# Transposing attention probabilities two units at a time, in row halves, in a fused transformer kernel

**Trace summary.** One profiled execution on the slowest core, in us unless ns is written; L12 is line 12 of the kernel. 1 busy time (PEld: TensorE's weight loads), 2 busy tenths in 40 slices (PEclk: granted clock), 3 DMA queues, 4 the chain that ended last, 5 costly groups with the idle time before them and its releaser, 6 DMA issues.

```text
span 1527.4 us, 37392 instructions
## 1 busy us (share of the span) xinstructions
PE 1480.1 (97%) x13829; PEld 1274.3 (83%) x13829; DVE 911.9 (60%) x2450; ACT 1013.2 (66%) x2958; POOL 844.3 (55%) x1401
## 2 busy tenths in 40 slices
PE   8999999999999999999999999999999998899998
PEld 7888778888889898878888888978888887777778
DVE  7566554555557655654445556654445558867774
ACT  7667676667661655767666773466666679888871
POOL 3665357676553544546666745156666755744431
PEclk9999999999999999999999999999999999999999
DMA  6223210001110200210010111110010121011000
GB/s 208 77 89 122 64 33 19 19 19 46 44 47 32 88 2 8 77 50 19 23 33 20 44 60 45 42 57 19 21 35 19 37 73 35 18 35 35 19 2 25
DMA packets 41619, 67.27 MB, mean 44 GB/s; under 512 B 8352, under 2 KB 16352, under 8 KB 41440
## 3 DMA queue, kind: packets, MB, share of 16 engines
q1 hardware_dynamic: 40848, 64.71, 13.4%
q10 hardware_dynamic: 592, 0.17, 0.0%
HBM read 59.33 MB, written 5.54 MB: 42 GB/s over the span
## 4 chain that ended last, share of the span: by engine, by line
PE 84%; ACT 5%; DVE 4%; POOL 3%; issue 3%; DMA 0%; DVEq 0%; SPq 0%; ACTq 0%; POOLq 0%
PE pG L1370 50%; PE pO L1370 13%; PE pG L1591 11%; PE pS L1370 10%; ACT P L1779 1%; DVE KF L1933 1%; PE pG L1652 1%; DVE nmax L1915 1%; POOL W L2073 1%; POOL P L2062 1%; DVE W L1863 0%; DVE full L1998 0%; POOL hT_lo L2153 0%; ACT QF_hi L1723 0%; ACT V L1765 0%
## 5 line engine op out<-in xcount | busy, mean ns | idle before, releaser
L2062 POOL TENSOR_SCALAR P<-P,rinv 112x375 f32<-112x375 f32 (+1 forms) x640 | 328.1, 525 | 235.0 <-DVE rinv L1939 234.6
L1779 ACT ACTIVATE P<-pS,nmax 112x375 f32<-112x375 f32 (+1 forms) x640 | 307.9, 495 | 100.9 <-DVE nmax L1915 100.9
L1370 PE MATMUL pG<-hT_hi,W 128*128 128x224 f32 (+2 forms) x1312 | 296.9, 305 | 5.4 <-POOL hT_lo L2153 2.0
L1792 ACT ACTIVATE PT<-pG 125x336 f32<-125x336 f32 (+1 forms) x448 | 197.1, 472 | 74.9 <-PE pG L1591 73.8
L1370 PEld LDWEIGHTS pG<-hT_hi,W 128*128 128x128 f32 x1312 | 221.1, 191 | 20.1 <-ACT whole_f L1727 4.0
L1915 DVE TENSOR_REDUCE nmax<-pS 112x1 f32<-112x375 f32 (+1 forms) x448 | 227.4, 548 | 6.9 <-PE pS L1370 5.3
L1370 PE MATMUL pG<-src,W 128*128 128x376 f32 (+1 forms) x956 | 220.3, 353 | 0.5 <-ACT whole_f L1727 0.2
L1591 PE MATMUL pG<-ident,P 112*126 112x112 f32 (+1 forms) x1472 | 209.3, 265 | 9.9 <-POOL P L2062 2.6
L1591 PEld LDWEIGHTS pG<-ident,P 112*126 112x126 f32 (+1 forms) x1472 | 153.9, 138 | 48.5 <-ACT PT L1792 8.9
L1370 PE MATMUL pG<-hT_lo,W 128*128 128x224 f32 (+2 forms) x656 | 194.2, 296 | 0.0
L1370 PEld LDWEIGHTS pG<-src,W 128*128 128x128 f32 (+1 forms) x956 | 158.0, 188 | 28.8 <-issue 25.1
(11 more groups left out here) (155 smaller groups left out, 2882.5 us busy)
## 6 DMA issues: line engine op xcount, KB each, us to landing
wraw<-wts SPq DMA_DIRECT2D x110, 256.0 KB, 2.5
src<-ctx_split SPq DMA_DIRECT2D x64, 282.0 KB, 3.1
ctx_split<-hid_lo_t SPq DMA_DIRECT2D x8, 564.0 KB, 3.6
whole_f<-wts SPq DMA_DIRECT2D x14, 256.0 KB, 6.2
V<-ctxT SPq DMA_DIRECT2D x8, 376.0 KB, 4.2
src_half<-ctx_split SPq DMA_DIRECT2D x21, 94.0 KB, 3.2
bo_b<-bo SPq DMA_DIRECT2D x10, 128.0 KB, 3.2
wraw<-wts SPq DMA_DIRECT2D x8, 64.0 KB
```

The lines of the kernel that those rows point to most:

```text
L1370: return nc.tensor.matmul(o, l, r, start=first, stop=last)
L1779: ins = act.activation(o, pS[U % 4][0:T, i * n:(i + 1) * n], ACT.Exp, bias=nmax[:, r, i:i + 1], accum_out=rsum[:, r, i:i + 1])
L1792: act.activation(o[0:sh.krows, 0:n], g[0:sh.krows, 0:n], ACT.Copy).then_inc(pt_ready, 1)
L2062: ins = pool.tensor_scalar(o, o, rinv[:, r, i:i + 1], st.nscale, ALU.mult, ALU.mult)
```

**Starting point.**

| | before |
|---|---|
| time, median of 3 runs | 1531.4 us (1530.03 to 1531.72) |
| profiled execution | 1529.37 us, span 1527.4 us, granted TensorE clock 1.0 |
| TensorE matmul busy (PE) | 1480.1 us, 97% of the span |
| TensorE weight load busy (PEld) | 1274.3 us, 83% |
| ScalarE busy (ACT) | 1013.2 us, 66% |
| VectorE busy (DVE) | 911.9 us, 60% |
| GpSimd busy (POOL) | 844.3 us, 55% |
| chain of waits, TensorE's share | 84% |

**Computes.**

```python
q = (xq @ Wq).reshape(B, N, HEADS, D_HEAD)
k = (xc @ Wk).reshape(B, S, HEADS, D_HEAD)
v = (xc @ Wv).reshape(B, S, HEADS, D_HEAD)
scores = jnp.einsum('bnhd,bshd->bhns', q, k) * scale
attn = jax.nn.softmax(scores, axis=-1)
out = jnp.einsum('bhns,bshd->bnhd', attn, v).reshape(B, N, HEADS * D_HEAD)
return out @ Wo + bo
```

**Change tried.** In the large stages the transposes of two neighbouring units become one step (`turn`), except for the last six units of the last batch of stages 1, 3 and 4. Every block is transposed as two halves of the 112 query rows: rows 0 to 63 into one PSUM bank, rows 64 to 111 into another. In cross-attention the first step of a set goes through the `pG` banks right behind the scores of the next set, the second one through two of the `pS` banks near the end of the window; in self-attention nearly every step is of the second sort. ScalarE copies the bank of rows 0 to 63 out for both units at once, VectorE that of rows 64 to 111. The scores of a set are issued by pairs of units, and a pair takes whichever two `pS` banks are next in turn, shared with the transposes. The instructions that TensorE runs before its first real work are other ones too.

```diff
+def one_by_one(s, b, u):
+    return STAGES[s].small or s in (1, 3, 4) and b == B - 1 and u >= 10
...
+def turned_in_ring(e):
+    if STAGES[e.s].self_ and e.kind == "turn":
+        return (e.b, e.i) == (B - 1, 1)
+    return e.kind == "trans" or e.kind == "turn" and e.i % 2 == 0
...
+def sets_of(s, b, i):
+    return [Ev("set", s, b, i, m) for m in range(len(SHAPES[s].beside(i)))]
...
+def score_banks(pe):
+    bank_of, before, owner, pairs = {}, {}, [None] * 4, 0
+    for e in pe:
+        if e.kind == "set":
+            us = [unit_no(e.s, e.b, u) for u in half_set(e)]
+            if STAGES[e.s].small:
+                places = [(U, U % 4) for U in us]
+            else:
+                places = [(U, 2 * (pairs % 2) + j) for j, U in enumerate(us)]
+                pairs += 1
+            places = [(U, ("unit", U), n) for U, n in places]
+        elif e.kind == "turn" and not turned_in_ring(e):
+            places = [(e, ("turn", e), 2 * (pairs % 2) + e.m)]
+            pairs += e.m
+        else:
+            continue
+        before[e] = [owner[n] for _, _, n in places]
+        for key, use, n in places:
+            bank_of[key], owner[n] = n, use
+    return bank_of, before
...
+        singles = [e for e in scored if e.kind == "trans"]
+        behind = [e for e in scored if e.kind == "turn" and turned_in_ring(e)]
+        at_end = [e for e in scored if e.kind == "turn" and not turned_in_ring(e)]
         if d.s == 5 and d.b < 3:
-            order += [held.pop(0), d]
+            order += [held.pop(0)] + sets_of(*d[1:4])
         else:
-            order.append(d)
+            order += sets_of(*d[1:4]) + behind
             if len(held) > 1:
                 order.append(held.pop(0))
         if n == 0:
...
+                order += early + keys
+                order += [Ev("vp", *o, 1), Ev("v", *o, 0), Ev("v", *o, 1)] + at_end + [joint._replace(m=1)]
             else:
-                order += (between(early, scored[:-1], 0, 1) if scored else early) + keys[:1] + scored[-1:] + keys[1:] + [joint]
+                order += early + keys + at_end + [joint]
         else:
...
+            order += (between(early, singles, 0) if singles else early) + work[len(early):] + at_end
+        scored = []
+        for u in SHAPES[d.s].units(d.i):
+            U = unit_no(d.s, d.b, u)
+            if one_by_one(d.s, d.b, u):
+                scored.append(turn_of(U))
+            elif u % 2 == 0:
+                scored += [turn_of(U, 0), turn_of(U, 1)]
         held.append(Ev("av", d.s, d.b, d.i))
...
+        def turned_pair(e):
+            U, sh = turn_units(e)[0], SHAPES[e.s]
+            n = 2 * sh.G * sh.KT
+            o = PT[0:sh.krows, turned_place(U)[1]:turned_place(U)[1] + n * T].rearrange("p (i t) -> p i t", t=T)
+            w = (64, T - 64)[e.m]
+            return o[:, :, 64 * e.m:64 * e.m + w], turn_bank(e)[0:sh.krows, 0:n * w].rearrange("p (i t) -> p i t", t=w)
+        def turn_bank(e):
+            return pG[work_no[e] % 3] if e in work_no else pS[bank_of[e]]
...
+        def score_banks_free(eng, e):
+            for use, n in filter(None, banks_before[e]):
+                if use == "unit":
+                    bank_read(eng, n)
+                else:
+                    turn_out(eng, n)
...
-            def turn_parts():
-
-                for cols in (64, 96, 125, 126):
-                    for _ in range(3):
-                        nc.tensor.transpose(pO[0:cols, 0:T], ident[0:T, 0:cols], ident[0:T, 0:T])
-                for cols in (64, 96, 125, 126):
-                    for _ in range(3):
-                        mm(pO[0:cols, 0:64], ident[0:T, 0:cols], ident[0:T, 0:64], True, True)
-                words = hid_lo_t[:, 7, 0:128]
-                pe.wait_ge(ident_rounded, 1)
-                for cols in (64, 126, 128):
-                    for _ in range(3):
-                        mm(pO[0:cols, 0:64], words[:, 0:cols], words[:, 0:64], True, True)
-                for cols in (64, 126):
-                    for _ in range(4):
-                        for r in range(2):
-                            rows = slice(64 * r, 64 * r + 64)
-                            nc.tensor.transpose(pS[r][0:cols, 0:64], ident[rows, 0:cols], ident[rows, 64 * r:64 * r + 64])
+            def turn_quarters(n):
+                for _ in range(n):
+                    for r in range(4):
+                        rows = slice(32 * r, 32 * r + 32)
+                        nc.tensor.transpose(pS[r][0:126, 0:32], ident[rows, 0:126], ident[rows, rows], tile_position=(32 * r, 0))
             turn_nothing(pO, 18)
             for e in order["pe"]:
                 s, b = e.s, e.b
                 if e == Ev("qk", 0, 0, 0):
-                    turn_nothing(pO, 4)
-                    turn_parts()
+                    turn_nothing(pO, 28)
+                    turn_quarters(5)
                 if e.kind != "lnt":
                     st, sh = STAGES[s], SHAPES[s]
...
+                elif e.kind == "turn":
+                    if not turned_in_ring(e):
+                        score_banks_free(pe, e)
+                    if e.m == 0:
+                        continue
+                    pe.wait_ge(normed, turn_units(e)[-1] + 1)
+                    n = T if st.self_ else KM + 1
+                    for j, U in enumerate(turn_units(e)):
+                        for i in range(sh.G * sh.KT):
+                            a = j * sh.G * sh.KT + i
+                            for m in range(2):
+                                rows = slice(64 * m, 64 + (T - 64) * m)
+                                w = rows.stop - rows.start
+                                ins = nc.tensor.transpose(turn_bank(e._replace(m=m))[0:n, a * w:(a + 1) * w],
+                                                          probs(U)[0][rows, i * sh.krows:i * sh.krows + n], ident[rows, rows])
+                    ins.then_inc(transposed, 2)
...
-                        wait(pe, pt_ready, unit(e, us[-1]) + 1)
+                        for m in range(1 if one_by_one(s, b, us[-1]) else 2):
+                            f = turn_of(unit(e, us[-1]), m)
+                            if f.kind == "turn":
+                                turn_out(pe, f)
+                            else:
+                                wait(pe, pt_ready, unit(f) + 1)
                         for i in range(sh.G):
...
+                elif e.kind == "turn":
+                    act.wait_ge(transposed, turn_units(e)[-1] + 1)
+                    turned_free(act, e)
+                    o, ps = turned_pair(e)
+                    act.activation(o, ps, ACT.Copy).then_inc(pt_ready, 2)
...
+                elif e.kind == "turn":
+                    dve.wait_ge(transposed, turn_units(e)[-1] + 1)
+                    turned_free(dve, e)
+                    o, ps = turned_pair(e)
+                    dve.tensor_copy(o, ps).then_inc(pt_low, 1)
```

More of the change, by code:

```diff
@@ L153, in set_of, with turn_of, turn_units, half_set @@
     return Ev("av", s, b, u // SHAPES[s].GS)
+def one_by_one(s, b, u):
+    return STAGES[s].small or s in (1, 3, 4) and b == B - 1 and u >= 10
+def turn_of(U, m=0):
+    s, b, u = UNITS[U]
+    return Ev("trans", s, b, u) if one_by_one(s, b, u) else Ev("turn", s, b, u // 2, m)
+def turn_units(e):
+    if e.kind == "trans":
+        return [unit_no(e.s, e.b, e.i)]
+    return [unit_no(e.s, e.b, 2 * e.i + j) for j in range(2)]
+def turned_in_ring(e):
+    if STAGES[e.s].self_ and e.kind == "turn":
+        return (e.b, e.i) == (B - 1, 1)
+    return e.kind == "trans" or e.kind == "turn" and e.i % 2 == 0
+def half_set(e):
+    return SHAPES[e.s].beside(e.i)[e.m]
+def sets_of(s, b, i):
[20 more added lines that the diff above has]
+    return bank_of, before
 def probs_place(U):
@@ L450, in tensor_order @@
             if d.i % 2 and values_joined(*o):
-                order += (between(early, scored, 0) if scored else early) + keys
-                order += [Ev("vp", *o, 1), Ev("v", *o, 0), Ev("v", *o, 1), joint._replace(m=1)]
+                order += early + keys
+                order += [Ev("vp", *o, 1), Ev("v", *o, 0), Ev("v", *o, 1)] + at_end + [joint._replace(m=1)]
             else:
-                order += (between(early, scored[:-1], 0, 1) if scored else early) + keys[:1] + scored[-1:] + keys[1:] + [joint]
+                order += early + keys + at_end + [joint]
         else:
-            order += (between(early, scored, 0) if scored else early) + work[len(early):]
-        scored = [Ev("trans", d.s, d.b, u) for u in SHAPES[d.s].units(d.i)]
+            order += (between(early, singles, 0) if singles else early) + work[len(early):] + at_end
[6 more added lines that the diff above has]
+                scored += [turn_of(U, 0), turn_of(U, 1)]
         held.append(Ev("av", d.s, d.b, d.i))
@@ L502 @@
 LATER = -2.
-AHEAD = dict(ta=1.5, tb=1.5, ql=1.5, q=2.5, v=2.5, k=1.5, qk=1.5, lnt=1.5, wo=1.5, ff2=1.5, ffg=1.5, ffa=1.5, raw=1.5, trans=2.5, ao=3.5, hn=.5)
```

(85 more changed lines are left out.)

5 lines of the change are left out of this document (1 added, 4 removed).

**Predicted.** The prediction took TensorE, busy for 97% of the span, to bound the kernel. 62 us less TensorE time, with 12 us taken off for new waits, left 50 us: 1482 us, range 1466 to 1508 us.

**After the run.** The kernel now needs 2.3% more time.

The changed kernel took 1564.9 us (1564.04 to 1566.98, four runs) against 1530.7 us before in the same runs: ratio 1.0226, 95% interval 1.0213 to 1.0239. It is slower by 34 us. The profiled execution has a span of 1563.1 us, where it was 1527.4.

What follows compares the result with a forecast made beforehand.

Steps and rivals of the forecast that it cites:

- That TensorE bounds the kernel, so that what it saves shows almost whole: Large stages: TensorE, busy for 97% of the span, runs without a gap, so its savings there should show almost whole.
- Waits at the score banks, charged 12 us: Large stages: scores wait for copies of transposed halves, self sets for the previous set's exponentials; 12 us taken off.
- The saving of 62 us: Large stages: half-row transposes save about 49 us over 183 cross steps and 13 us over 32 self steps.
- The way to a slower kernel: In 128 windows TensorE waits 0.5 us at the score banks and halves do not overlap: near 1560 us; slower had 0.06.

**Why the prediction was wrong.**

**That TensorE bounds the kernel, so that what it saves shows almost whole.** This step failed. TensorE bounded the kernel before, busy for 97% of the span, with no wait for another engine over 4.3 us in total. The change altered its order. TensorE was busy for 24 us less and without work for 60 us more.

**Main cause: the transposes that stand right behind the scores.** They need two of the three `pG` banks at the very moment when all three hold keys and values that joint matmuls finished 1.0 us earlier. ScalarE copies two of these pieces, and one more out of `pO`, one after the other (0.5 to 0.6 us each). TensorE sat idle 0.5 us in 33 windows for that, 16.8 us in all, and the projections that follow waited another 13.2 us for ScalarE's copy of the halves. At two feed-forward windows the same transposes waited 3.6 us each for VectorE's copies of hidden tiles. With these transposes moved behind the value product, nothing else edited, the kernel took 1532.8 us instead of 1564.9, 32 us less: the 16.8 us were gone, the 13.2 were 5.0, and the 3.6 were 2.3. The prediction weighed the score banks only and put the waits at `pG` at nothing, without a reason.

**Waits at the score banks, charged 12 us.** The mechanism was there and the size was near for the banks alone. Scores waited 8.9 us for VectorE's copy of the lower halves and 4.8 us for exponentials (3.8 us of them at once), 13.7 us where the kernel before had 3.7. What the prediction had nothing for in the self-attention stages stands beside that: value products waited 8.0 us for VectorE's copy of the lower halves, where they had waited for none before, and half clock followed. With the self stages put back as they were the kernel took 1546.5 us, 18 us less; the 4.8 and the 8.0 us were gone, the 8.9 us were 7.5, and the time at half clock fell from 27 to 10 us. The 18 us are net of the shorter transposes of these stages: by the medians four old blocks took 0.37 us, twice that for two units, against 0.48 us for a step of 16 halves, some 8 us over 32 steps.

**The saving of 62 us.** This term was mis-sized. A cross step was forecast at 0.45 us and took 0.45 us (median of 183 steps, first start to the next work), a self step forecast at 0.43 us took 0.48. What failed is the price of the old transposes: about 0.7 us for two cross units, midway between the distance of starts, 0.56 us, and the busy time of the group, 142 ns each. That busy time holds the tail of the last transpose, which overlaps the next work. By time to the next start the old ones took 0.22 us for three and 0.56 us for six, 98 ns each over the kernel, so two units cost 0.44 to 0.59 us; two self units were put at 0.85 us and cost 0.73. Over the kernel the saving was 33 us, 144.4 to 111.3, not 62. In the new places whole rows cost more: with whole rows put back there the kernel took 1606.8 us, 42 us more, and a step of six took 0.72 us, as the work behind it started later than it did in the old places.

**The clock.** The prediction took full clock for granted. There were six stretches at half clock, 27 us together; taking half of the 24 us of work in them as lost gives an estimate of 12 us, which no run isolated. The five longest waits of the large stages (3.8, 3.6, 3.6, 2.4 and 2.4 us) each have one near them; in the kernel that has the transposes through `pG` behind the value product and the self stages as before, where the idle time was down to 58.3 us, two were left and the mean granted clock was 0.998. The row halves do not lower it: with whole rows it was 0.991 too. The Trainium skill, "TensorE: Matmul & The Clock Gate", section "What's actually happening", has a gate that sets the clock by how busy the engine has recently been. The clock of 0.50 from 36.6 us on, 0.9 us behind the end of the 3.8 us wait, agrees.

**The way to a slower kernel** was put at waits of 0.5 us at the score banks in each of 128 windows and halves that do not overlap, near 1560 us. That number stands near the measured one by luck. Its own terms, 64 us of waits and no saving, give about 1595 us; and the waits came mostly in another place, at the `pG` banks and in 33 windows, while the halves did overlap. A chance of 0.06 for slower was far too small for a change that rearranges who holds seven of the eight PSUM banks.

So the sum that was measured is, in the profile: 33 us saved by the transposes, 60 us of new idle time, and 9 us more for all other work, which holds nearly all of the 12 us estimated for half clock: 36 us longer. With the transposes through `pG` behind the value product and the self stages as before, the kernel took 1518.8 us, 12 us under the kernel before: the two edits, worth 32 and 18 us apart, gave 46 us together, and what is left of the change in cross-attention is a gain.

**What to carry to other kernels.**

When transposes or any other step move to a new place in TensorE's order, look for each bank they need at what was in it, which engine copies that out, and how many copies stand ahead of it in that engine's queue at that moment; work that needs no bank of that kind, here the value product, belongs in between. Price an old instruction by the distance from its start to the next start, not by its busy time, which holds a tail that overlaps what follows. New long waits of TensorE may cost more than they last: here an estimated 12 us at half clock stand beside the 60 us of idle time.

**What was not expected of the hardware.**

A wait of 1.7 us for VectorE's copy was already followed by a stretch at half clock (at 125.4 us), while the kernel before had one of 2.1 us at 36.9 us and kept full clock throughout. In the kernel of 1518.8 us two waits of 2.3 us stand ahead of the first transposes behind a feed-forward part: one, which ended at 420.6 us, had half clock behind it, the other, at 897.4 us, had none. Length alone does not tell which wait brings one on. In the changed kernel a pair of row halves took 62 ns from start to start in cross-attention (126 stationary columns) and 56 ns in self-attention (112), on the median, against 96 ns for a whole block: about six tenths, close to the 64 moving columns in place of 112 (0.57). The starts are not even: in cross-attention the half of 48 rows starts 49 ns after that of 64 rows, and the next half of 64 rows 12 ns after that. That the upper and the lower half really run side by side in the middle of other work had not been certain.
